# Contiguous weight runs, more filler products and a shorter tail in a mixing and sign-weight feed-forward kernel

### What does this kernel compute?

```python
h = gelu(embedding @ W0 + b0); h = gelu(h @ W1 + b1)
att = softmax(h @ W2 + b2)
agg_w = einsum('bk,koi->boi', att, weight[..., 0]); agg_b = att @ bias_k
cond = einsum('boi,bih->boh', agg_w, x) + agg_b[:, :, None]
xf = cond.reshape(-1, H)
routing = softmax(xf @ gate_w.T)
in_scale = routing @ in_channel_scale; out_scale = routing @ out_channel_scale
out = x + (xf * in_scale) @ sign(ffn_weight).T * out_scale + bias
```

### What does the change do?

- The weights are laid out in memory so that each piece gives a partition one run of 8 KB, where it was four rows of 2 KB.
- The last piece is loaded in two halves with a semaphore each, and the last two chunks are signed one at a time; the main products wait accordingly.
- 12 more filler products stand before the first gate turn, 13 more before the first input scales.
- The first bias is kept by ScalarE ahead of its wait for a small store, not behind that store and the load that follows it.
- The 19 unread products at the end become 12, of other layouts, into another PSUM bank.

```diff
-        w_pieces = ffn_wT.rearrange("(g c p) (n w) -> n g p c w", p=P, c=GC, w=NW)
+        w_pieces = ffn_wT.rearrange("(n g p) w -> n g p w", g=NG, p=P)
...
-                sp.dma_start(w_loaded[:, n, group(g), :], w_pieces[n, g]).then_inc(w_in[u], DMA)
+                piece = w_loaded[:, n, group(g), :].rearrange("p c w -> p (c w)")
+                ends = (0, GC * NW) if u < NB * NG - 1 else (0, GC * NW // 2, GC * NW)
+                for i in range(len(ends) - 1):
+                    sp.dma_start(piece[:, ends[i]:ends[i + 1]], w_pieces[n, g, :, ends[i]:ends[i + 1]])\
+                      .then_inc(w_in[u + i], DMA)
...
-                    if c % GC == 0:
-                        act.wait_ge(w_in[NG * n + c // GC], DMA)
-                    nc.scalar.activation(signs[:, n, c:c + SC, :], w_loaded[:, n, c:c + SC, :],
-                                         ACT.Sign).then_inc(w_signed, 1)
+                    last = u == NB * SPB - 1
+                    if c % GC == 0 or last:
+                        act.wait_ge(w_in[NG * n + c // GC + int(last)], DMA)
+                    for i in range(c, c + SC, 1 if last else SC):
+                        end = i + 1 if last else c + SC
+                        nc.scalar.activation(signs[:, n, i:end, :], w_loaded[:, n, i:end, :],
+                                             ACT.Sign).then_inc(w_signed, 1)
...
+            keep_first_bias()
             act.wait_ge(bias_parts_stored, DMA)
             act.dma_start(bias_part_rows, bias_part_table).then_inc(bias_parts_in, DMA)
-            keep_first_bias()
...
             gate_chunks(0)
+            keep_warm(12)
             gate_turn(0)
...
             route_transpose(0)
+            keep_warm(13)
             pe.wait_ge(stacked, 1)
...
-                    if loading and half == 0 and k % SC == 0:
-                        pe.wait_ge(w_signed, n * SPB + k // SC + 1)
+                    if loading and half == 0 and (k % SC == 0 or m == NB * MM - 2):
+                        pe.wait_ge(w_signed, n * SPB + k // SC + 1 + int(m == NB * MM - 2))
...
             flat = signs[:, 0, 0, :]
-            for lanes, times in ((16, 10), (32, 9)):
-                line = flat.rearrange("p (a l s) -> p l a s", l=lanes, s=RUN)
-                to = ring[0][:, :].rearrange("p (l a s) -> p l a s", l=lanes, s=RUN)
-                for _ in range(times):
+            lanes4 = flat.rearrange("p (a l s) -> p l a s", l=LANES, s=RUN)
+            lanes2 = flat.rearrange("p (a l s) -> p l a s", l=2, s=RUN)
+            out4 = spare[:, :].rearrange("p (a l s) -> p l a s", l=LANES, s=RUN)
+            for line, to in ((flat, out4), (lanes4, out4), (lanes2, spare[:, :].rearrange("p (l a s) -> p l a s", l=2, s=RUN))):
+                for _ in range(4):
                     nc.tensor.matmul(to, halves[1][:, 0, 0, :], line, start=True, stop=True)
```

More of the change, by code:

```diff
@@ L29, in adaln_ffn @@
     NC = H // P
-    NB = ffn_wT.shape[1] // NW
+    NB = H // NW
     GC = NW // P
@@ L142, in adaln_ffn @@
         x_in = [[sem(f"x_in{i}_{n}") for n in range(NB)] for i in range(2)]
-        w_in = [sem(f"w_in{i}") for i in range(NB * NG)]
+        w_in = [sem(f"w_in{i}") for i in range(NB * NG + 1)]
         w_signed = sem("w_signed")
@@ L257, in step @@
                         sp.wait_ge(w_in[NB * NG - 1], DMA)
+                        sp.wait_ge(w_in[NB * NG], DMA)
                     for i in ((0, 1) if loading and n == 1 else (n,)):
@@ L818 @@
     ffn_wT = a["L0_ffn_weight"].T.reshape(H, -1, LANES, NW // LANES // RUN, RUN).transpose(0, 1, 3, 2, 4)
+    ffn_wT = ffn_wT.reshape(-1, NW // P_, P_, H // NW, NW).transpose(3, 0, 2, 1, 4)
     laid = {
@@ L822 @@
         "mixT": a["L0_cond_weight"][..., 0].transpose(2, 0, 1),
-        "ffn_wT": ffn_wT.reshape(H, -1),
+        "ffn_wT": ffn_wT.reshape(-1, NW // P_ * NW),
         "ffn_bias": a["L0_ffn_bias"],
```

### What does the profiler show before the change?

The page is one execution under the profiler, slowest core; times in us unless marked ns, Lnnn a source line. Parts: engine busy times, 40 slices in busy tenths (PEclk is TensorE's granted clock), DMA queues, the critical chain, the costliest instruction groups (busy, mean ns, idle before and its releaser), DMA issues.

```text
span 1150.2 us, 19549 instructions
## 1 busy us (share of the span) xinstructions
PE 1144.9 (100%) x6995; PEld 953.0 (83%) x6995; DVE 581.6 (51%) x1433; ACT 212.2 (18%) x430; POOL 187.2 (16%) x164
## 2 busy tenths in 40 slices
PE   8999999999999999999999999999999999999999
PEld 6888888888888888888888888888888888888887
DVE  5545555445565445555454654455554546544541
ACT  5921011111111110111111111111111111111110
POOL 4311011111011110111110111101111101111010
PEclk8999999999999999999999999999999999999999
DMA  9921221111211211211112112112111121121100
GB/s 332 386 101 53 66 72 52 65 57 55 75 57 57 72 53 62 75 54 60 57 55 75 57 57 75 54 57 75 57 57 57 55 75 61 53 75 56 57 37 37
DMA packets 50966, 87.54 MB, mean 76 GB/s; under 512 B 5476, under 2 KB 9732, under 8 KB 50951
## 3 DMA queue, kind: packets, MB, share of 16 engines
q1 hardware_dynamic: 50208, 87.21, 22.1%
q10 hardware_dynamic: 742, 0.11, 0.1%
HBM read 53.72 MB, written 33.58 MB: 76 GB/s over the span
## 4 chain that ended last, share of the span: by engine, by line
PE 98%; DMA 1%; ACT 1%; POOL 0%; issue 0%; ACTq 0%; DVE 0%; POOLq 0%
PE main L610 81%; PE ring L483 8%; PE small L495 3%; PE ring L520 2%; PE spare L483 1%; PE ring L529 1%; PE small L502 1%; DMA bias_part_table<-results 1%; PE ring L640 0%; PE main L540 0%; ACT signs L343 0%; PE small L506 0%; ACT bias_rows L357 0%; ACT L395 0%; PE ring L552 0%
## 5 line engine op out<-in xcount | busy, mean ns | idle before, releaser
L610 PE MATMUL main<-signs,halves 128*128 128x512 f32 x4096 | 945.0, 388 | 0.0
L610 PEld LDWEIGHTS main<-signs,halves 128*128 128x128 f32 x4096 | 763.0, 188 | 153.4 <-issue 0.7
L308 POOL TENSOR_TENSOR xs<-xs,bias_rows 128x512 f32<-128x512 f32 x128 | 174.3, 1394 | 900.3 <-PE spare L483 892.5
L725 DVE TENSOR_TENSOR results<-main,out_scale 128x512 f32<-128x512 f32 x128 | 88.3, 689 | 287.5 <-PE main L610 224.4
L676 DVE TENSOR_TENSOR y<-ring,bias_y 128x512 f32<-128x512 f32 (+1 forms) x128 | 76.8, 622 | 218.6 <-PE ring L483 215.8
L729 DVE TENSOR_TENSOR results<-results,xs 128x512 f32<-128x512 f32 x128 | 105.8, 826 | 13.7 <-POOL xs L308 0.5
L349 ACT ACTIVATE halves<-y 128x512 fp32r<-128x512 f32 x128 | 79.8, 633 | 164.2 <-DVE y L688 164.2
L483 PEld LDWEIGHTS ring<-mixed,xs 128*128 128x128 f32 x896 | 105.0, 192 | 3.7 <-DVE mixed L660 1.4
L362 ACT ACTIVATE gate_parts<-small 128x128 f32<-128x128 f32 x32 | 8.8, 276 | 537.5 <-PE small L495 537.5
L483 PE MATMUL ring<-mixed,xs 128*128 128x128 f32 x896 | 105.7, 275 | 1.2 <-DVE mixed L660 1.2
L683 DVE TENSOR_TENSOR halves<-y,halves 128x512 fp32r<-128x512 f32 x128 | 88.0, 688 | 9.1 <-ACT halves L349 3.0
(11 more groups left out here) (87 smaller groups left out, 200.0 us busy)
## 6 DMA issues: line engine op xcount, KB each, us to landing
xs<-in_x SPq DMA_DIRECT2D x128, 256.0 KB, 3.1
out<-results SPq DMA_DIRECT2D x128, 256.0 KB, 2.5
w_loaded<-in_ffn_wT SPq DMA_DIRECT2D x16, 1024.0 KB, 8.4
bias_y<-bias_table SPq DMA_DIRECT2D x30, 64.0 KB, 3.5
out_scale<-in_scales SPq DMA_DIRECT2D x1, 512.0 KB, 4.8
mix_w<-in_mixT SPq DMA_DIRECT2D x1, 512.0 KB, 5.6
mlp_in<-in_mlp SPq DMA_DIRECT2D x1, 217.0 KB, 2.5
gate<-in_gate_w SPq DMA_DIRECT2D x1, 64.0 KB, 2.4
```

The lines of the kernel that those rows point to most:

```text
L308: nc.gpsimd.tensor_tensor(xs[odd][:, columns(n)], xs[odd][:, columns(n)], bias_rows[:, columns(n)], ALU.add).then_inc(x_biased, 1)
L610: done = nc.tensor.matmul(main[n % 2][:, :].rearrange("p (l a s) -> p l a s", l=LANES, s=RUN), halves[odd][:, k, half, :], signs[:, n, k, ...
L725: nc.vector.tensor_tensor(results[n % 2][:, :], main[n % 2][:, :], out_scale[:, columns(n)], ALU.mult).then_inc(scaled, 1)
```

### How long did it take before?

| | |
|---|---|
| median of 3 runs | 1151.72 us (1151.59 to 1154.34) |
| the profiled execution's own time | 1151.97 us |
| its span in the profile | 1150.2 us |
| TensorE busy (PE, products) | 1144.9 us, 100% of the span |
| mean granted TensorE clock | 0.997 |
| main products (L610) | 4096, 945.0 us |

### What did the forecast say?

TensorE, busy for the whole span, was taken as the bound. Of 2.7 us at the start 2.3 were kept; with 1.1 us at the end that made 3.4 us, so 1148.3 us, range 1147.1 to 1150.8 us.

### Did it help?

The kernel needs nearly the same time, 0.4% more.

The changed kernel takes 1156.3 us (median of 6 runs, 1155.21 to 1159.88), beside 1152.11 us for the kernel before (median of 6). The ratio is 1.004, with a 95% interval of 1.0028 to 1.0051: slower by 0.4%. The prediction was 1148.3 us with a range to 1150.8 us, so it missed both the sign and the range. The profiled execution is the longest of the six, 1159.88 us, with a span (first to last instruction) of 1158.1 us, 7.9 us over that of before.

What follows compares the result with a forecast made beforehand.

Steps and rivals of the forecast that it cites:

- the sum: Whole kernel: 2.3 us kept at the start plus 1.1 us at the end make 3.4 us, giving 1148.3 us.
- a possible gain in rate: Weight stream: longer runs may raise the rate a little above 385 GB/s; no time was given for it.
- the strongest way to a slower time: Before the loop: 8 KB runs delay ScalarE's small transfers by a microsecond or two each, clock falls, 1155.5 us; slower 0.07.
- The new fillers: Before the loop: keeping the clock up gives back 1.2 us for old fillers and about as much for main products.
- The weights as the next limit: First step: the last block's products wait for signs of late weights, so 2.3 of 2.7 us are kept.
- the 2.7 us won at the start: Start of the first step: full clock for fillers and main products, plus about 0.3 us from the earlier bias.
- The halves and finer signs: Last weight piece: half lands 1.4 us before the whole; with finer signs, about half the would-be loss is saved.
- The early first bias: Before the loop: bias kept earlier than 15.13 us adds about 0.3 us, since ScalarE's signs then limit.
- The tail: Kernel's end: twelve products finish before the store, so SyncE's 1.1 us wait for TensorE goes.

### Why was the prediction wrong?

The main cause of the slower time: while the weights stream in runs of 8 KB, the 12 KB store of the bias parts takes 12.6 us where it took 7.9 us. ScalarE waits for that store in order, ahead of the signs and the gate parts, and TensorE waits 4.35 us for the gate parts; behind that wait its granted clock is 0.50 until about 34 us. The first gate turn (TensorE's transpose of those parts) comes 4.6 us later and the first step's output scales 6.1 us later. The kernel before with nothing but the new layout and its 8 KB runs took 5.5 us more. The changed kernel with its first five weight pieces in 2 KB transfers, and the same layout, had the store in 7.2 us and ran at 0.9976 of the kernel before, where the changed kernel ran at 1.004.

- **The step that failed is the sum, which charged the longer runs nothing.** The forecast counted them as a possible gain in rate, and named the delay of small transfers only as the strongest way to a slower time, "by a microsecond or two", 1155.5 us, with a chance of 0.07 for slower. That way was the right one, and its end came near (1156.3 us measured); but the delay was 4.7 us, and not rare: both profiles with 8 KB runs beside the store show it (12.6 and 12.7 us), none of the five with 2 KB does (7.2 to 7.9 us). The hint was in the trace of before: 12 KB took 7.9 us beside the weights, where stores of 256 KB, in longer rows, took 2.5 us in the loop without them, and ScalarE's next work hung on it.
- **What is slowed is not every small transfer.** The store of the bias table (16 KB, rows of 512 bytes), issued a little later, took 5.2 us beside 5.8 before; a 64 KB load after that took 6.8 us beside 5.3. The slow one writes 3 x 128 rows of 32 bytes. By the trace's count the weights' queue moved its 20 MB in 4475 packets, before in 10242. The Trainium skill, "DMA: Bandwidth & Descriptors", section "Queues, rings and completion order", says that a DMA engine takes turns between queues and drains a whole packet from one before it goes on. That agrees with a store of many pieces waiting longer when the other queue's packets are larger; no run here shows the turns themselves, and why the 16 KB store was spared stays open.
- **The new fillers were to keep the clock up and give back 2.4 us: the means was wrong, the size about right.** With the fillers and rows of 2 KB the granted clock still averaged 0.69 from 20 to 25 us of the profile, and in 2 of 10 runs the mean clock shows the whole fall, in 12 of 25 without any of the change; these are too few to tell whether the fillers help at all. Without them, and with the first five weight pieces in 2 KB transfers, it was 1.00 in the profile, with the fall in the mean clock of 1 of 8 runs, and the time was the same as with them (0.9977 and 0.9976 of before). So the fillers were neither enough nor needed. In the changed kernel, at half clock, they even stood in the way: they ended 1.1 us after the routing weights were ready. Where the clock stayed up, the first input scales to the first output scales took 5.23 us for 7.79, 2.6 us less. What the two kernels that hold it in nearly every run share is runs of 2 KB first and 8 KB after; why the clock holds there was not settled.
- **The weights as the next limit: right, but the loss was put too low.** The forecast let them take 0.4 us of the 2.7 us won at the start. With rows of 2 KB the changed kernel won 1.4 us before the first step and lost 1.3 us in it; TensorE waited 0.8 us for signs of the last piece. The halves and finer signs were not enough at 384 to 389 GB/s. That fits the kernel before, which gains at most 0.8 us in the runs where its clock does not fall. At the 416 to 420 GB/s of the long runs the first step lost at most 0.4 us. The long runs help exactly there.
- **The early first bias: right.** With rows of 2 KB, where the store took 7.8 us, the first gate turn came at 18.89 us for 19.14, some 0.3 us earlier, as forecast.
- **The tail: right in size.** SyncE's wait of 1.1 us for TensorE at the end was to go; the stretch behind the last main product is 1.0 us shorter in the changed kernel, and with the tail alone the time fell by 0.9 us, with an interval that just includes zero.
- **Without the held-up store the forecast would have stood only in part.** With the weights back in rows of 2 KB the changed kernel ran at 0.9995 of before, which makes 1151.5 us of 1152.11, outside the range of 1147.1 to 1150.8 us. With only the first five pieces in 2 KB it ran at 0.9976, which makes 1149.4 us, inside it, but with a clock that the fillers did not save.

### What carries over to other kernels?

Before lengthening the runs of a bulk stream, list the small transfers that are under way beside it and the engine that waits for each in order. One that already takes longer than a far larger transfer takes without the stream is a charge to put in the sum, not in the tail of the range. Long runs can be kept for the part of the stream that has no such neighbour. A filler's worth is read from the clock of a run without it, not from the gap that it fills; and a fall of the clock seen in one trace is first looked for in the clocks of the other runs.

### What was not expected?

The loop's steps were not of one length. In the profile of before 29 steps take 35.07 to 35.08 us each; in the changed kernel two of three take about 35.19 us, and most of the difference lies in the 36 main products behind the gate turn. A short and a long step of the changed kernel:

```profile
538.27 8.29 PE L620 MATMUL main<-signs,halves 128*128 128x512 f32 x36
...
573.34 8.39 PE L620 MATMUL main<-signs,halves 128*128 128x512 f32 x36
```

Seven kernels were profiled in all. The three that have the new fillers also lose some 0.5 us in the first step behind the loop, where TensorE idles for nothing that the profile shows; the four others do not. In the changed kernel:

```profile
1095.98 3.28 PE L491 MATMUL ring<-mixed,xs 128*128 128x128 f32 x28 [0.36 <-issue]
```

Together this is the 2.8 us that the changed kernel's profile loses between the second output scales and the unread products. The loss over that stretch differs between profiles of kernels with the same TensorE program (3.1 us with the weights in rows of 2 KB, 1.3 us with the first five pieces in 2 KB transfers), and the kernel without the new fillers lost 2.5 us there, so it can't be put down to a part of the change, and it stays open. The clock column also missed something: for 8 to 13 us it says 1.00 in all seven, but the 24 fillers that start there took 1.51 us in four profiles and 2.74 us in three, the length that they have at 0.50.
